# A graph layer on TensorE: count windows of 5, 4 and 4 lists made three at a time, and one PSUM bank shared by two tiles

**Profiler page.** The page is one execution under the profiler, slowest core; times in us unless marked ns, Lnnn a source line. Parts: engine busy times, 40 slices in busy tenths (PEclk is TensorE's granted clock), DMA queues, the critical chain, the costliest instruction groups (busy, mean ns, idle before and its releaser), DMA issues.

```text
span 951.5 us, 24443 instructions
## 1 busy us (share of the span) xinstructions
PE 784.1 (82%) x9359; PEld 646.8 (68%) x9359; DVE 740.8 (78%) x1648; ACT 507.1 (53%) x1384; POOL 630.3 (66%) x604
## 2 busy tenths in 40 slices
PE   2557454005899999999999999999999999999992
PEld 2447454003688778787788888888888888887871
DVE  9998886897486878778687787878787877787743
ACT  4958877984354545444444454445544455444430
POOL 3789995004777766767777777777767777777600
PEclk9999655555899999999999999999999999999996
DMA  9500000355555555656565665565556656565510
GB/s 311 163 10 2 3 1 1 112 202 179 159 169 170 170 164 153 179 161 181 169 181 170 180 174 166 171 177 173 167 169 177 172 161 185 167 180 162 156 29 17
DMA packets 62445, 137.76 MB, mean 145 GB/s; under 512 B 10646, under 2 KB 36308, under 8 KB 62324
## 3 DMA queue, kind: packets, MB, share of 16 engines
q0 software_dynamic: 34480, 105.55, 39.3%
q1 hardware_dynamic: 27844, 30.60, 9.6%
HBM read 120.07 MB, written 16.03 MB: 143 GB/s over the span
## 4 chain that ended last, share of the span: by engine, by line
PE 62%; POOL 11%; DVE 10%; issue 7%; ACT 5%; DMA 3%; POOLq 1%; DVEq 0%; SPq 0%; ACTq 0%
PE g_ps L931 34%; PE emb_ps L975 9%; PE win_ps L918 9%; PE grp_ps L901 7%; POOL lo_hotp L311 5%; POOL y_rows L783 4%; POOL words L286 2%; PE uvT_ps L953 2%; ACT lo_hotp L485 2%; DVE rest L449 1%; DMA y_rows<-y_parts,idx_tab 1%; DVE stage L455 1%; DMA xb<-in_x_dram 1%; ACT lo_step L491 1%; DVE yp L436 1%
## 5 line engine op out<-in xcount | busy, mean ns | idle before, releaser
L783 POOL DMA_INDIRECT y_rows<-y_parts,idx_tab x520 | 498.6, 959 | 178.9 <-issue 138.0
L931 PE MATMUL g_ps<-yp,counts 128*128 128x512 f32 x1617 | 441.1, 409 | 0.0
L816 ACT CAST counts<-win_ps 128x392 fp32r<-128x392 f32 x528 | 230.5, 489 | 295.3 <-PE win_ps L918 292.9
L931 PEld LDWEIGHTS g_ps<-yp,counts 128*128 128x128 f32 x1617 | 287.0, 190 | 48.3
L1041 DVE TENSOR_TENSOR key_hot<-iota_w,pairs 128x784 bf16<-128x784 bf16 x264 | 148.2, 562 | 135.7 <-PE win_ps L918 134.0
L918 PE MATMUL win_ps<-key_hot,lo_hot 128*128 128x98 bf16 x2112 | 142.8, 211 | 60.4 <-DVE lo_hot L1041 58.0
L1041 DVE TENSOR_TENSOR lo_hot<-iota_w,pairs 128x1024 bf16<-128x1024 bf16 x264 | 179.8, 681 | 0.0
L918 PEld LDWEIGHTS win_ps<-key_hot,lo_hot 128*128 128x128 bf16 x2112 | 110.8, 99 | 99.5 <-DVE lo_hot L1041 66.7
L311 POOL TENSOR_TENSOR lo_hotp<-iota_half,lo 128x2048 bf16<-128x2048 bf16 x28 | 102.1, 3691 | 3.5 <-PE step_ps L583 3.4
L975 PE MATMUL emb_ps<-w_sb,uvT 128*128 128x256 f32 x392 | 97.7, 393 | 2.9 <-ACT uvT L843 2.9
L901 PEld LDWEIGHTS grp_ps<-hot,y_rows 128*128 128x128 bf16 x3120 | 86.1, 96 | 17.6 <-issue 8.6
(11 more groups left out here) (150 smaller groups left out, 753.2 us busy)
## 6 DMA issues: line engine op xcount, KB each, us to landing
y_rows<-y_parts,idx_tab POOLq DMA_INDIRECT x520
y_parts<-stage SPq DMA_DIRECT2D x7, 1152.0 KB, 4.6
xs<-in_x_dram SPq DMA_DIRECT2D x1, 6144.0 KB
xb<-in_x_dram SPq DMA_DIRECT2D x48, 128.0 KB
out_dram<-emb SPq DMA_DIRECT2D x48, 128.0 KB
y_parts<-stage SPq DMA_DIRECT2D x1, 960.0 KB, 5.1
src_i<-in_src_t_dram SPq DMA_DIRECT2D x1, 784.0 KB, 4.6
w_sb<-in_L_gnn_W_dram SPq DMA_DIRECT2D x2, 256.0 KB
```

The lines of the kernel that those rows point to most:

```text
L783: nc.gpsimd.indirect_dma_start(out=y_rows[:, k % RING, t, :], out_offset=None, in_=y_dram[:, :], in_offset=bass.IndirectOffsetOnAxis(ap=id ...
L816: nc.scalar.copy(counts[:, c % 2, :, i * WN:(i + 1) * WN], win_ps[:, i % 2, 0:KEYS].rearrange("p (d s) -> p s d", s=BLOCKS)).then_inc(s_cn ...
L931: last = nc.tensor.matmul(g_ps[:, c % 2, :], counts[:, c % 2, s, :], yp[:, s, :], start=(s == 0), stop=(s == BLOCKS - 1))
```

**Timings so far.**

| | before |
|---|---|
| time, median of 3 | 953.57 us |
| the profiled execution | 953.38 us, span 951.5 us |
| TensorE busy (matmuls / weight loads) | 784.1 / 646.8 us |
| VectorE, ScalarE, GpSimd busy | 740.8, 507.1, 630.3 us |
| chain that ended last, TensorE's share | 62% |
| products `g_ps` (512 columns) | 1617 records, 409 ns each in the profile |
| window matmuls `win_ps` (98 columns) | 2112, in 264 pairs of windows |

**Computes.**

```python
t1 = feat @ W1
msg = t1[src] + feat[src] * feat[dst] @ W2
scale = jnp.sqrt(out_deg[src]) * jnp.sqrt(out_deg[dst])
msg = msg / scale[:, None]
agg = jax.ops.segment_sum(msg, dst, num_segments=n)
embed = jnp.where(in_cnt[:, None] > 0, t1 + agg, jnp.zeros_like(t1)) + b
embed = jax.nn.leaky_relu(embed, negative_slope=0.01)
embed = embed / jnp.maximum(jnp.linalg.norm(embed, axis=1, keepdims=True), 1e-12)
return _layernorm(x + embed)
```

**Patch.** A dense block's 64 lists are now 15 windows of 5, 4, 4, 5, 4, 4, ... and at last 4, 4, 4 lists, where they were 16 windows of 4. Windows are made three at a time, in every third slot, into three PSUM banks; the third bank is that of `emb_ps`, which now is the same tile as `uvT_ps`, so the transposes of a block wait for the embedding before it to be read. A block's 49 products are spread over 15 slots. The ring of one-hot tiles has 2 places of 13 lists (it had 3 of 8), so that VectorE fills a place once the windows of the same slot have been made; it waited for those of the pair before. `low_sum` lies in `uv`. The slots of the gathered groups and the order of the calls within a slot on VectorE change too.

```diff
@@ -21,10 +21,10 @@
 GATHER_BLOCKS = 16
-FIRST_SLOT = 17
-SLOTS_A_GROUP = (79, 10)
+FIRST_SLOT = 16
+SLOTS_A_GROUP = (765, 100)
 LIST_N = 2
-LISTS_W = 4
+WINDOW_LISTS = (5, 4, 4) * 4 + (4, 4, 4)
 LIST_STEP = 32
@@ -42,9 +42,9 @@
 LAST_SOONER = 3
-HOT_WINDOWS = 2
-HOT_RING = 3
-PAIR_RING = 4
+HOT_WINDOWS = 3
+HOT_RING = 2
+PAIR_RING = 3
 SPAN = 7
@@ -62,21 +62,18 @@
     GT = -(-(GROUPS + 1) // QUARTERS) * QUARTERS * TILES
-    WN = LISTS_W * LIST_N
-    WT = LISTS_W
-    WB = P // WN
-    HT2 = HOT_WINDOWS * WT
+    LISTS_B = sum(WINDOW_LISTS)
+    WB = len(WINDOW_LISTS)
+    HT2 = max(sum(WINDOW_LISTS[i:i + HOT_WINDOWS]) for i in range(0, WB, HOT_WINDOWS))
     BATCHES = BD * WB // HOT_WINDOWS
-    LISTS_B = WB * WT
     SETS = -(-BLOCKS * LISTS_B // P)
...
     LKEYS = LIST_N * BLOCKS
-    KEYS = LISTS_W * LKEYS
     TAB = DSETS * P
     assert BG * LISTS_B % P == 0 and TAB >= BD * LISTS_B and LKEYS % 2 == 0 and LKEYS <= P
-    assert WB % HOT_WINDOWS == 0 and TILES % UNIT == 0
+    assert LISTS_B * LIST_N == P and max(WINDOW_LISTS) * LKEYS <= 512 and WB % HOT_WINDOWS == 0 and TILES % UNIT == 0
     ROW_CHUNKS = starts.shape[1]
@@ -637,8 +634,8 @@
             xb = sb2("xb", [P, 2, D], F32)
-            low_sum = sb2("low_sum", [P, D], F32)
             uv = sb2("uv", [P, 2, D], F32)
+            low_sum = uv[:, 0, :]
             uvT = sb2("uvT", [P, 2 * H, P], F32)
@@ -656,10 +653,10 @@
             grp_ps = ps2("grp_ps", [P, 512])
-            win_ps = ps2("win_ps", [P, 2, 512])
+            win_ps = ps2("win_ps", [P, HOT_WINDOWS, 512])
             g_ps = ps2("g_ps", [P, 2, 512])
             uvT_ps = ps2("uvT_ps", [P, 512])
-            emb_ps = ps2("emb_ps", [P, 512])
+            emb_ps = uvT_ps
 
@@ -691,14 +688,23 @@
             WINDOWS = BD * WB
+
+            def lists_of(u):
+                c, i = divmod(min(u, WINDOWS), WB)
+                return c * LISTS_B + sum(WINDOW_LISTS[:i])
+
+            def batch_lists(Q):
+                return lists_of(Q * HOT_WINDOWS), lists_of((Q + 1) * HOT_WINDOWS)
+
             PRODUCTS = (BD + 1) * WB
...
             SUMS_AFTER = 4
+            EMBED_AFTER = 10
             slots = [FIRST_SLOT + g * SLOTS_A_GROUP[0] // SLOTS_A_GROUP[1] for g in range(GROUPS)]
-            slots = [slot + slot % HOT_WINDOWS for slot in slots]
+            slots = [slot + -slot % HOT_WINDOWS for slot in slots]
 
@@ -718,7 +724,7 @@
                     if at <= slots[g] < at + SUMS_AFTER + 2:
-                        slots[g] = at + SUMS_AFTER + 2
+                        slots[g] = at + SUMS_AFTER + 2 + -(at + SUMS_AFTER + 2) % HOT_WINDOWS
                     if g >= 1:
@@ -799,8 +805,9 @@
                             act.wait_ge(s_lo, Q - PAIR_RING + 1)
-                        nc.scalar.copy(pairs[:, Q % PAIR_RING, :, :, :],
-                                       tab[:, :, Q * HT2:(Q + 1) * HT2].unsqueeze(3).to_broadcast([P, 2, HT2, 2])
+                        l0, l1 = batch_lists(Q)
+                        nc.scalar.copy(pairs[:, Q % PAIR_RING, :, 0:l1 - l0, :],
+                                       tab[:, :, l0:l1].unsqueeze(3).to_broadcast([P, 2, l1 - l0, 2])
                                        ).then_inc(s_pairs, 1)
@@ -813,8 +820,9 @@
                             act.wait_ge(s_dense, c - 1)
-                        nc.scalar.copy(counts[:, c % 2, :, i * WN:(i + 1) * WN],
-                                       win_ps[:, i % 2, 0:KEYS].rearrange("p (d s) -> p s d", s=BLOCKS)
+                        l0, l1 = lists_of(u) - c * LISTS_B, lists_of(u + 1) - c * LISTS_B
+                        nc.scalar.copy(counts[:, c % 2, :, l0 * LIST_N:l1 * LIST_N],
+                                       win_ps[:, u % HOT_WINDOWS, 0:(l1 - l0) * LKEYS].rearrange("p (d s) -> p s d", s=BLOCKS)
                                        ).then_inc(s_cnt, 1)
@@ -830,9 +838,9 @@
                         act.wait_ge(s_dense, b + 1)
-                        if b >= 1:
-                            act.wait_ge(s_whole, b)
-                        nc.scalar.activation(low_sum[:, :], g_ps[:, b % 2, D:HALVES * D], ACT.Copy,
+                        if n >= 1:
+                            act.wait_ge(s_uvT, n)
+                        nc.scalar.activation(low_sum, g_ps[:, b % 2, D:HALVES * D], ACT.Copy,
                                              scale=rs[:, at:at + 1]).then_inc(s_lowsum, 1)
@@ -846,7 +854,7 @@
                         act.wait_ge(s_emb, n + 1)
-                        read = sum(ends[end_of[0, b]][0] <= ends[n][0] + 10 for b in range(BG))
+                        read = sum(ends[end_of[0, b]][0] <= ends[n][0] + EMBED_AFTER for b in range(BG))
                         if read:
@@ -863,7 +871,7 @@
                         if u % HOT_WINDOWS == 0 and u < WINDOWS:
-                            for w in range(u, u + HOT_WINDOWS):
+                            for w in range(u, min(u + HOT_WINDOWS, WINDOWS)):
                                 keep_counts(w)
@@ -875,9 +883,9 @@
                             copy_uvT(n)
-                        for n in ends_due(u, 10):
+                        for n in ends_due(u, EMBED_AFTER):
                             row_norm(n)
-                        for n in ends_due(u, 13):
+                        for n in ends_due(u, EMBED_AFTER + 3):
                             row_std(n)
@@ -908,14 +916,14 @@
 
-                        i, Q = u % WB, u // HOT_WINDOWS
+                        Q = u // HOT_WINDOWS
                         if u % HOT_WINDOWS == 0:
                             pe.wait_ge(s_lo, Q + 1)
-                        if u >= 2:
-                            pe.wait_ge(s_cnt, u - 1)
-                        for t in range(WT):
-                            of = (u % HOT_WINDOWS) * WT + t
-                            last = nc.tensor.matmul(win_ps[:, i % 2, t * LKEYS:(t + 1) * LKEYS],
+                        if u >= HOT_WINDOWS:
+                            pe.wait_ge(s_cnt, u - HOT_WINDOWS + 1)
+                        for t in range(lists_of(u + 1) - lists_of(u)):
+                            of = lists_of(u) - batch_lists(Q)[0] + t
+                            last = nc.tensor.matmul(win_ps[:, u % HOT_WINDOWS, t * LKEYS:(t + 1) * LKEYS],
                                                     lo_hot[:, Q % HOT_RING, of, :],
@@ -947,7 +955,7 @@
                         if n >= 1:
-                            pe.wait_ge(s_uvc, n)
+                            pe.wait_ge(s_emb, n)
                         for i in range(2):
@@ -958,8 +966,6 @@
                         pe.wait_ge(s_uvc, n + 1)
-                        if n >= 1:
-                            pe.wait_ge(s_emb, n)
                         if n < TALLY:
@@ -1038,11 +1044,13 @@
                         cols, hots = ((LKEYS, key_hot), (P, lo_hot))[k]
+                        l0, l1 = batch_lists(Q)
+                        tiles = l1 - l0
                         last = nc.vector.tensor_tensor(
-                            hots[:, Q % HOT_RING, :, :].rearrange("p t (c two) -> p t c two", two=2),
+                            hots[:, Q % HOT_RING, 0:tiles, :].rearrange("p t (c two) -> p t c two", two=2),
                             iota_bps[:, 0:cols].rearrange("p (c two) -> p c two", two=2).unsqueeze(1)
-                            .to_broadcast([P, HT2, cols // 2, 2]),
-                            pairs[:, Q % PAIR_RING, k, :, :].unsqueeze(2).to_broadcast([P, HT2, cols // 2, 2]),
+                            .to_broadcast([P, tiles, cols // 2, 2]),
+                            pairs[:, Q % PAIR_RING, k, 0:tiles, :].unsqueeze(2).to_broadcast([P, tiles, cols // 2, 2]),
                             ALU.is_equal)
@@ -1069,7 +1077,7 @@
                             nc.vector.scalar_tensor_tensor(out=uv[:, 1, :], in0=g_ps[:, b % 2, 0:D],
-                                                           scalar=rs[:, at:at + 1], in1=low_sum[:, :],
+                                                           scalar=rs[:, at:at + 1], in1=low_sum,
                                                            op0=ALU.mult, op1=ALU.add).then_inc(s_whole, 1)
@@ -1147,21 +1155,10 @@
 
-                    for Q in range(2):
+                    for Q in range(HOT_RING):
                         place_hots(Q, 0)
...
                     for u in range(ALL):
-                        if u < WINDOWS and u // HOT_WINDOWS + 2 < BATCHES:
-                            Q, k = u // HOT_WINDOWS + 2, u % HOT_WINDOWS
-                            if k == 0 and u >= HOT_WINDOWS:
-                                dve.wait_ge(s_win, u)
-                            place_hots(Q, k)
-                        if u in hot_at:
-                            one_hots(hot_at[u])
-                        for n in ends_due(u, SUMS_AFTER):
-                            sums(n)
-                            if n < TALLY:
-                                list_masks(n)
                         if u in acc_at:
@@ -1169,12 +1166,23 @@
```

(19 more changed lines are left out.)

**Estimate beforehand.** The prediction took TensorE to set the pace from 320 to 930 us, so its standstills add to the end. Its terms, -14 - 4 + 36 + 10 + 2 = +30 us, shaded to +26, gave 980 us, range 940 to 996.

**After the run.** Run time went up by 7.9%.

The changed kernel takes 1030.22 us (median of 4 runs, 1024.77 to 1033.05) against 953.69 us (median of 4): ratio 1.079, 95% interval 1.076 to 1.082. It is 76.5 us slower. The profiled execution took 1029.2 us, its span is 1027.4 us.

What follows compares the result with a forecast made beforehand.

Steps and rivals of the forecast that it cites:

- VectorE's release delays u and v, and TensorE waits at each dense block: Dense blocks: VectorE's 3.2 us after its release against ten products, 2.1 us; TensorE waits about 1.1 us before the transposes.
- The same price for all dense blocks: Transposes of dense blocks: about 1.1 us waited at each of 33 blocks, 36 us added in all.
- A wait at the gathered blocks, 10 us: 16 gathered blocks: the embedding of the block before also stands ahead, 0.6 us each, 10 us added.
- The clock: Stretch 320 to 930 us: TensorE taken as busy 602.8 of 610 us at full clock; no term for a fall.
- 99 fewer switches from products to windows give back 14 us: Window loads: switches fall from 264 to 165, at 0.14 us idle per pair, so 14 us are saved.
- 4 us less of waiting for the copy of the transposes: Gathered blocks: the copy no longer queues behind three counts copies; its 11.3 us of waits shrink by about 4 us.
- Tail behind the shared bank, 2 us: End of the kernel: the last gathered block's end falls into the tail behind the shared bank, 2 us added.
- forecast sum of 30 us: Whole kernel: -14 - 4 + 36 + 10 + 2 = +30 us, shaded to +26 for slack where VectorE arrives early.

**Why the prediction was wrong in size, though right in direction.**

The prediction said slower, 980 us with a range up to 996; the changed kernel took 1030.2 us. What failed was the size: it put one price of 1.1 us on the wait at every dense block, nothing on the clock behind a wait, and took off 14 us for fewer switches that did not come back. The main cause of the 76.5 us is the later release of VectorE. With two places of one-hots instead of three, VectorE may fill a place only when the windows of the same slot have been made, one batch later than before. Everything that it does for the end of a block, in program order behind that wait, comes later, and TensorE, which sets the pace, stands at the transposes. The two places with the later release alone, put into the kernel before, made it 75.8 us slower (1029.5 us). With the early release put back into the changed kernel (with the weights and one block of scaled rows replaced by others to make room) it took 967.4 us, against 1026.2 us with the late release and the same replacements. So the late release accounts for 59 us of the 72 us by which that changed kernel is slower than the kernel before. That the release alone costs as much in the old layout as the whole change does is partly chance: there TensorE's listed waits for u and v are 23.2 us and for ScalarE's copy of the transposes 27.4 us, and between 250 and 985 us the clock fell three times; in the changed kernel the waits are 59.9 and 2.3 us, and the clock fell 13 times.

Point by point:

- **VectorE's release delays u and v, and TensorE waits at each dense block: right, and the size was right where it was derived.** The prediction put 1.1 us on each of 33 dense blocks, as 3.2 us of VectorE's work less ten products of 0.21 us. The first four waits of the changed kernel, with no gathered block in between, are 0.90, 0.92, 0.94 and 0.95 us. In the second, the ten products, from 278.84 at 0.243 us each, could have handed over at 281.27, and the transposes began at 282.34, 1.07 us later. Two errors nearly cancel in this: the products last 2.43 us and not 2.1, and from the end of the windows (279.01) to the transposes it took 3.33 us and not 3.2.
- **The same price for all dense blocks: this step failed.** Of 31 waits from 250 to 1000 us, 20 are 1.77 to 3.49 us long and sum to 47.6 us; the other 11 sum to 11.1 us. The sum counted what stands between the release and u and v, and left out what VectorE still has to do when the release comes. In the block whose transposes began at 644.18, after a wait of 2.65 us, the windows had been made from 638.38 on; but VectorE was at the embedding of the block before until 640.05, and the addition of a gathered group started only 0.96 us later. The waits at dense blocks were forecast at 36 us and measured 58.7 us. With u and v made a slot earlier and ahead of the one-hots they fell from 59.9 to 33.2 us, and the kernel took 1023.5 us. VectorE then waited 36.1 us for x, whose load goes out only behind the normalisation of an earlier block; neither this load nor that order was in the sum.
- **A wait at the gathered blocks, 10 us: it did not come in that form.** TensorE's matmuls show none for u and v of a gathered block; its loader stands idle 4.8 us there. The embedding of the block before, for which these 10 us were put, stood ahead of u and v at dense blocks instead, as at 644.18.
- **The clock: left out of the sum.** The prediction took every wait at its own length. In or right behind 13 of the 20 longer waits the granted clock fell to 0.50, 12 times for about 3 us and once for about 7, and at none of the 11 shorter ones. Summed over stretches of 1 us from 250 to 1000 us, that is 23.9 us of full-speed time lost (1 less the granted clock, times length): 1.7 us at each fall and 3.4 us at the long one. Granted clocks of 1.00 and 0.50 are the two levels of 2.4 and 1.2 GHz. The Trainium skill (TensorE: Matmul & The Clock Gate, Part 1, What's actually happening) gives the same two levels for the busy and the idle array. The section on HAM oscillation on the same page of the Trainium skill tells of a kernel that pays for the slow clock again in each tile because it waits in each; this trace agrees, with 13 falls, where the kernel before shows none from 260 to 930 us.
- **99 fewer switches from products to windows give back 14 us: this failed.** The prediction took the idle time of the weight loader ahead of the windows for time lost. It did shrink, from 31.4 to 17.1 us, but a block took no less. From one block's transposes to the next, the kernel before took 283.13 - 263.41 = 19.72 us, and the changed kernel 282.34 - 261.53 = 20.81 us: 1.09 us more, of which 1.07 us is the stand at the transposes, so nothing is left of the 0.42 us that three fewer switches were to give. Both stretches hold 49 products, 64 window matmuls and two groups at full clock. Six products ahead of a window took 261.58 - 260.11 = 1.47 us before (0.245 each), ten took 271.32 - 268.89 = 2.43 us after (0.243 each). So the pace hardly depends on how often the products are interrupted, and it is 0.24 us for a product, not the 0.21 us that the prediction read from the loads.
- **4 us less of waiting for the copy of the transposes: as forecast.** The loader's idle time ahead of the first group that needs the copy fell from 11.3 to 7.7 us.
- **Tail behind the shared bank, 2 us: small, though about twice the forecast.** From the last dense block's transposes to the end of the span it was 951.5 - 931.51 = 20.0 us and is 1027.4 - 1003.10 = 24.3 us. That is 4.3 us more. The shared bank made the transposes wait for the embedding once, for 1.1 us.

Together: the waits for u and v rose by 57.7 us where 46 had been put, the falls of the clock took up to 23.9 us where nothing had been put, and the 14 us did not come back. These three add about 50 us to the forecast sum of 30 us, and the tail 2 more; measured were 76.5. The 5 us too many are not itemised; part is overlap, as TensorE stood still during part of a fall.

The lines of the two kernels for one block, the kernel before first, then the changed one:

```profile
263.41 0.60 PE L953 MATMUL uvT_ps<-ident,uv 128*128 128x128 f32 x4
...
283.13 0.60 PE L953 MATMUL uvT_ps<-ident,uv 128*128 128x128 f32 x4
```

```profile
261.53 0.66 PE L961 MATMUL uvT_ps<-ident,uv 128*128 128x128 f32 x4 [0.90 <-DVE uv L1084]
...
282.34 0.66 PE L961 MATMUL uvT_ps<-ident,uv 128*128 128x128 f32 x4 [0.92 <-DVE uv L1084]
```

Three things stay open. The rest of the change costs 13 us even with the early release (ratio 1.013, 1.010 to 1.016); that run waits 21.6 us for gathered rows where the kernel before waits 6.6, and has a longer tail, but the windows in threes, the moved group slots, the ring of `pairs` with one place less, the order of VectorE's calls and the shared bank were not run apart. With 5 places of gathered rows instead of 7 the changed kernel with the early release was 43 us slower than the kernel before with 5 places (1044.3 and 1001.2 us); that the moved group slots make the demand for rows less even was not tested. And the 75.8 us of the late release in the kernel before are itemised only in part.

**What to carry to other kernels.**

When a ring loses a place, ask from when on the engine that fills it may run, and follow everything that stands behind that wait in its program: here a place of one-hots, which held no result, set when u, v, the normalisation and the next load of x could be done. Count from the release not only the work behind it but also the work that is unfinished when it comes, and look at the uneven blocks as well as the plain one. Where the clock fell here, it mostly cost 1.7 us on top of the wait, nearly double for a wait of 1.77 us and two thirds more for one of 2.65 us, so the price of a wait is read from the stretch behind it.

**What the runs showed of the hardware that was not expected.**

- Waits of 1.77 to 3.49 us ahead of the transposes went with a fall of the granted clock to 0.50 in 13 of 20 cases, waits of 0.90 to 1.47 us in none of 11. Equal waits did not always have the same effect: 1.77 us at 667.09 was followed by the low clock, 2.73 us at 496.29 was not.
- The late release moved a delay from one engine to another: in the kernel before with this part alone TensorE's matmuls waited 23.2 us for VectorE and 27.4 us for ScalarE's copy of the transposes (6.3 us before), because ScalarE had first to wait for VectorE's normalisation of the block before (124.4 us from 320 us on, 59.0 before) and then to copy the counts.
- Idle time of the weight loader ahead of a group of small matmuls (31.4 us) was not time that the matmuls lost: with 14 us less of it a block took no less, once the wait at its transposes is taken off.
- A listed wait of the matmuls was less than the time lost: 0.43 us were listed in a block that took 0.78 us longer (20.50 against 19.72 us, the late release in the kernel before), and 0.92 us in one that took 1.09 us longer.
